# Experts' hidden rows with the experts innermost: bias in ScalarE's eviction, the mask as a VectorE product

**Trace summary.** The page is one execution under the profiler, slowest core; times in us unless marked ns, Lnnn a source line. Parts: engine busy times, 40 slices in busy tenths (PEclk is TensorE's granted clock), DMA queues, the critical chain, the costliest instruction groups (busy, mean ns, idle before and its releaser), DMA issues.

```text
span 90.5 us, 1758 instructions; the slowest of 8 cores (89.1 to 90.5 us)
## 1 busy us (share of the span) xinstructions
PE 83.3 (92%) x576; PEld 73.9 (82%) x576; DVE 62.4 (69%) x172; ACT 51.3 (57%) x125; POOL 35.4 (39%) x77
## 2 busy tenths in 40 slices
PE   4999999869949999889999999999999999999970
PEld 1358998668928888769999998999999989999960
DVE  1057635279975798995898895759998698484640
ACT  0514361499999996847785474547673622415410
POOL 7019990199997879057430006630000002000000
PEclk9999999999999999999999999999999999999999
DMA  0798998800000000000000000000001001000201
GB/s 0 186 340 184 325 304 300 295 33 0 0 4 7 0 0 0 0 0 7 0 0 0 0 0 0 7 0 0 0 0 58 0 11 58 0 0 0 65 0 58
DMA packets 2715, 5.07 MB, mean 56 GB/s; under 512 B 433, under 2 KB 1170, under 8 KB 2578
## 3 DMA queue, kind: packets, MB, share of 16 engines
q1 hardware_dynamic: 2416, 4.56, 16.5%
q10 hardware_dynamic: 290, 0.39, 1.5%
HBM read 4.43 MB, written 0.52 MB: 55 GB/s over the span
## 4 chain that ended last, share of the span: by engine, by line
PE 70%; DMA 14%; ACT 4%; SPq 3%; DVE 3%; issue 2%; DVEq 0%
DMA ew_raw<-in_expert_w 14%; PE bank L525 7%; PE bank L526 7%; PE bank L527 7%; PE bank L636 6%; PE bank L781 4%; PE bank L782 4%; PE bank L785 4%; PE bank L647 4%; PE bank L763 4%; PE bank L681 3%; PE bank L682 3%; PE bank L686 3%; PE bank L692 2%; PE bank L577 2%
## 5 line engine op out<-in xcount | busy, mean ns | idle before, releaser
L881 ACT ACTIVATE gact<-bank,gbias 128x256 f32<-128x256 f32 (+1 forms) x52 | 21.4, 493 | 10.8 <-PE bank L686 7.8
L901 ACT ACTIVATE hm_hi<-bank 128x512 fp32r<-128x512 f32 x16 | 9.2, 595 | 6.2 <-PE bank L527 5.5
L928 DVE SCALAR_TENSOR_TENSOR hm_lo<-bank,hm_hi 128x512 fp32r<-128x512 f32 x16 | 10.7, 685 | 1.6 <-ACT hm_hi L901 1.5
L449 POOL TENSOR_TENSOR x2T<-h_of_p,xT 128x64 f32<-128x64 f32 (+6 forms) x18 | 7.0, 413 | 12.2 <-DVE h_of_p L1029 12.2
L421 POOL TENSOR_TENSOR ve<-mv,eps 128x2 f32<-128x2 f32 x8 | 1.8, 227 | 20.6 <-DVE mv L937 20.6
L781 PE MATMUL bank<-hm_hi,ew_hi 128*128 128x256 f32 x32 | 8.9, 302 | 0.0
L525 PE MATMUL bank<-xn2T_hi,ew_hi 128*128 128x256 f32 x24 | 8.8, 365 | 0.0
L782 PE MATMUL bank<-hm_hi,ew_lo 128*128 128x256 f32 x32 | 8.2, 279 | 0.0
L887 ACT ACTIVATE tc<-cell 128x256 f32<-128x256 f32 (+1 forms) x15 | 6.4, 434 | 2.8 <-DVE cell L1003 2.1
L429 POOL TENSOR_TENSOR lw_lo<-lw_raw,lw_hi 128x256 fp32r<-128x256 f32 x10 | 7.9, 802 | 0.0
L636 PE MATMUL bank<-h_of_p,lw_whole 128*128 128x256 f32 x28 | 6.8, 382 | 1.2 <-DVE h_of_p L1029 1.2
(11 more groups left out here) (140 smaller groups left out, 240.1 us busy)
## 6 DMA issues: line engine op xcount, KB each, us to landing
lw_raw<-in_lstm_w SPq DMA_DIRECT2D x5, 256.0 KB, 11.5
ew_raw<-in_expert_w SPq DMA_DIRECT2D x1, 1040.0 KB, 12.8
x_nat<-in_x_nat SPq DMA_DIRECT2D x2, 256.0 KB, 4.8
lw_whole<-in_lstm_w SPq DMA_DIRECT2D x2, 256.0 KB, 7.4
xT<-in_xT SPq DMA_DIRECT2D x1, 512.0 KB, 9.3
out_x<-x_nat SPq DMA_DIRECT2D x4, 128.0 KB, 1.9
adj<-in_adjT ACTq DMA_DIRECT2D x1, 256.0 KB, 6.1
gw<-in_gnn_w ACTq DMA_DIRECT2D x1, 128.0 KB, 4.9
```

The source lines that it names most:

```text
L881: nc.scalar.activation(gact[:, BUFFER[k], q, 0:N], gate_ps(k, i, q), ACT.Tanh if q == G_ else ACT.Sigmoid, bias=gbias[:, b:b + 1]).then_in ...
L901: nc.scalar.activation(hm_hi[i % NHM][:, :], mid_bank(k, j)[:, :], ACT.Relu).then_inc(hm_hi_ready, 1)
L928: return nc.vector.scalar_tensor_tensor(out=dst, in0=src, scalar=0.0, in1=hi.bitcast(F32), op0=ALU.max, op1=ALU.subtract)
```

**Timings so far.**

| | us |
|---|---|
| time before, median of 3 runs | 92.02 (91.63 to 92.52) |
| span of the profiled execution, slowest core (core 6) | 90.5 |
| spans of the 8 cores | 89.1 to 90.5 |
| PE busy | 83.3 (92%) |
| DVE busy | 62.4 (69%) |
| ACT busy | 51.3 (57%) |
| POOL busy | 35.4 (39%) |

**Task.**

```python
x = x + gnn_lstm(layernorm(x))      # x: [32, 256, 128] float32
x = x + ffn(layernorm(x))

def gnn_lstm(x):
    h = relu(einsum('ts,bsh->bth', adj, x @ Wg0 + bg0))
    h = relu(einsum('ts,bsh->bth', adj, h @ Wg1 + bg1))
    for p in range(1, 5):           # windows of p tokens, an LSTM of p steps from a zero state
        nw = T // p
        last = lstm_last(Wih[p - 1], Whh[p - 1], bih[p - 1], bhh[p - 1], windows(h, p))
        h = h.at[:, arange(nw) * p + (p - 1), :].set(last)
    return h

def ffn(x):                         # 32 experts of 32 hidden rows, one expert for each token
    idx = argmax(x @ router_w.T + router_b)
    h = relu(x @ W1[idx] + b1[idx])
    return relu(h @ W2[idx] + b2[idx])
```

**Change tried.** Hidden rows are laid out experts innermost: the 128 partitions of a tile are 4 groups of 32 experts, so that the transposed one-hot, repeated four times, lines up with every tile. The load of W1 stays in the order of the source, and the split into high and low parts reads it with a stride; W2 is put into the new order by 32 DMAs of 16 KB. W1 and the router's weights are loaded ahead of it. The bias is now a column for each tile (`b1`), added by ScalarE as it evicts each half of a unit with the ReLU (Er). VectorE multiplies the result by the one-hot (Ek). ScalarE makes the high part (Em), GpSimd the low part in 13 of the 16 units, and VectorE in units 0, 2 and 3 of the last block. The 32 bias products are gone, and all first products are Ew. The order of the units is new on every engine.

```diff
--- before.py
+++ after.py
@@ -43,7 +43,6 @@
...
 BLOCK = BTILES * P
 QP = 2
-
-W1_AHEAD = [(0, 0), (0, 1), (NBLOCK - 1, 0), (NBLOCK - 1, 1)]
+NUNIT = 4
+
+LO_ON_DVE = [(NBLOCK - 1, 0), (NBLOCK - 1, 2), (NBLOCK - 1, 3)]
+
+
+def lo_until(k, j):
+
+    units = [(b, n) for b in range(k + 1) for n in range(NUNIT) if (b, n) <= (k, j)]
+    return sum(1 for u in units if (u in LO_ON_DVE) == ((k, j) in LO_ON_DVE))
...
 ORDER = {
     "PE":
-        "warm10 t0 gb wc t2 t1 u0 t3 u1 u2 y0 y1 y2 z0 u3 z2 z1 a0 a1 y3 X00 z3 X10 a2 a3 X20 X30 X40 X50 Et0 X41  "
-        "H41 Ex0 X51 El0 H51 Eo0 Ew00 Ew01 Eb00 Eb01 X60 Et1 Eb02 X61 H61 Eb03 Ex1 X62 El1 H62 Eq00 Eo1 Eq01 Eq02  "
-        "Eb10 X63 Eb11 X64 Et2 H64 Eb12 Eq03 X65 Ex2 H65 Eb13 El2 X66 H66 Eq10 Eo2 Eq11 Eq12 Eb20 Et3 Eq13 Eb21 Eq20  "
-        "Eb22 Ex3 Eq21 Eb23 El3 Ew31 Eq22 Ew30 Eo3 Eq23 Eb30 Eb31 Eb32 Eq30 Eb33 Eq31 Eq32 Eq33",
+        "warm10 t0 t1 wc t2 gb t3 u1 u0 u3 y1 y0 u2 z1 y3 z0 y2 a0 a1 z3 z2 X00 a2 X10 a3 X20 X30 X40 X50 Et0 X41 H41  "
+        "Ex0 X51 El0 H51 Ew00 Ew01 Ew02 Eo0 X60 Ew03 Et1 X61 H61 Ex1 Eq00 X62 El1 H62 Ew10 Eq01 Ew11 Eq02 Ew12 Eo1  "
+        "X63 Ew13 X64 Et2 H64 X65 Eq03 Ex2 H65 Ew20 El2 X66 H66 Eq10 Ew21 Eo2 Ew22 Eq11 Et3 Eq12 Eq13 Ew23 Ex3 Eq20  "
+        "El3 Ew30 Ew31 Ew32 Eo3 Eq21 Eq22 Eq23 Ew33 Eq30 Eq31 Eq32 Eq33",
     "ACT":
-        "load table t0 wc gb t1 t2 y0 t3 lw0 adj y1 y2 a0 ew0 ew1 a1 y3 ew2 G00 G10 a2 T00 T10 a3 lw1 G20 G30 T20  "
-        "T30 lw2 G40 hb0 T40 G50 eb hb1 T50 G41 Ex0 hb2 T41 hb3 lw3 G51 Eo0 T51 lw4 Em00 G60 T60 Em01 Em02 ew3 G61  "
-        "Ex1 T61 Em03 G62 Eo1 T62 Em10 G63 T63 G64 T64 Em11 Em12 Ex2 G65 Em13 T65 G66 Eo2 T66 Em20 Em21 Ex3 Em22  "
-        "Em23 Eo3 Em30 Em31 Em32 Em33",
+        "load table t0 wc t1 gb t3 lw0 t2 y1 y0 adj y2 y3 a0 a1 ew0 lw1 G00 T00 a2 G10 a3 T10 G20 G30 T20 T30 G40 eb  "
+        "hb0 hb1 T40 ew1 G50 ew2 lw2 T50 Ex0 G41 hb2 hb3 lw3 T41 G51 Er00 T51 Er01 lw4 Eo0 ew3 G60 T60 Er02 Er03 Em00  "
+        "Em01 G61 Ex1 Em02 T61 G62 Er10 T62 Em03 Er11 Eo1 G63 T63 Er12 Em10 G64 Er13 T64 Em11 Ex2 G65 Er20 T65 Em12  "
+        "G66 T66 Em13 Eo2 Er21 Er22 Em20 Em21 Ex3 Er23 Em22 Em23 Er30 Er31 Eo3 Er32 Em30 Em31 Er33 Em32 Em33",
     "DVE":
-        "ls0 ls1 ls3 ls2 u0 u1 u2 z0 u3 z1 a0 z2 eb0 a1 eb1 eb2 z3 C00 C10 a2 K00 a3 K10 eb3 C20 C30 K20 K30 eb4 C40  "
-        "Es0 K40 C50 En0 b1 K50 C41 Ex0 K41 Ep0 Eg0 Ec0 Er0 Eh0 C51 L41 K51 L51 Em00 Es1 C60 K60 L60 Em01 En1 Em02  "
-        "C61 Ex1 K61 L61 Ep1 Eg1 Ec1 Er1 Eh1 C62 Em03 K62 L62 C63 Em10 K63 L63 Es2 C64 En2 K64 L64 Em11 Em12 Ex2 C65  "
-        "Ef0 Ep2 K65 L65 Eg2 Ec2 Er2 Eh2 C66 K66 L66 Em13 Es3 Ef1 Em20 En3 Em21 Ex3 Em22 Ep3 Eg3 Ec3 Er3 Eh3 Em23  "
-        "Ef2 Em30 Em31 Em32 Em33 Ef3",
+        "ls1 ls0 ls3 u1 u0 u3 ls2 u2 z1 z0 a0 z2 z3 eb0 eb1 a1 C00 eb2 eb3 a2 C10 eb4 a3 K00 C20 K10 C30 K20 K30 C40  "
+        "Es0 K40 En0 C50 Ex0 K50 C41 Ep0 Eg0 Ec0 K41 Er0 L41 C51 Eh0 K51 L51 Ek00 Ek01 C60 Es1 K60 L60 En1 Ek02 Ek03  "
+        "C61 Ex1 K61 L61 Ep1 Eg1 Ec1 Er1 Eh1 C62 K62 L62 Ek10 Ek11 C63 K63 L63 Ek12 Es2 C64 En2 K64 L64 Ek13 Ex2 C65  "
+        "Ep2 Ef0 K65 L65 Eg2 Ec2 Er2 Eh2 C66 K66 L66 Ek20 Es3 Ek21 Ef1 En3 Ek22 Ex3 Ek23 Ep3 Eg3 Ec3 Er3 Eh3 Ek30  "
+        "Ek31 Ek32 Ef2 Em30 Ek33 Em32 Em33 Ef3",
     "Pool":
-        "const0 lp0 lp1 const1 lp2 gbias lp3 mask lw0a lw0b ew0a ew0b ew1a ew1b ew2a ew2b e10 lw1a lw1b e20 e11 e12  "
-        "e13 lw2a lw2b p0 hb0 hb1 e21 hb2 e22 hb3 e23 e30 e31 lw3a lw3b p1 ew3a lw4a e4 ew3b lw4b p2 p3",
+        "const0 const1 lp1 lp0 lp3 lw0a lw0b lp2 gbias e10 e11 e12 e20 e13 ew0a e21 e22 hb0 p0 ew0b hb1 ew1a lw1a  "
+        "lw1b lw2a ew1b ew2a lw2b lw3a lw3b ew2b hb2 hb3 e23 e30 e31 p1 Em00 lw4a Em01 lw4b ew3a ew3b Em02 Em03 e4  "
+        "Em10 p2 Em11 Em12 Em13 p3 Em20 Em21 Em22 Em23 Em31",
 }
...
+        lb_raw = sb("lb_raw", [P, 2 * 4 * MP])
+        b1 = sb("b1", [P, EQ])
+        eb_raw = sb("eb_raw", [3 * E, P + E])
 
...
-        b1_sel = sb("b1_sel", [4 * E, E, HE], BF16)
...
         mv1 = sb("mv1", [P, TILES, 2])
@@ -267,6 +273,7 @@
 
         NHM = 4
         hm_hi, hm_lo = ([t[:, n, :] for n in range(NHM)] for t in hi_lo("hm", [P, NHM, QP * BLOCK]))
+        hm = [t[:, 2 * n:2 * n + 2, :].rearrange("p b t -> p (b t)") for t in (x_t, u_s) for n in range(2)]
...
-        RB_AT = HE + P
+        RB_AT = P
         PIECE = E * HE // 2
+
+        def in_tiles(w, n, half, count):
+
+            c = slice(n * PIECE + half * 2 * P, n * PIECE + half * 2 * P + count * 2 * P)
+            return w[:, c].rearrange("p (j r e) -> p j r e", r=HE // EQ, e=E) if n < 2 else w[:, c]
+
+        def raw_tiles(n, half, count):
+
+            if n >= 2:
+                return in_tiles(ew_raw, n, half, count)
+            at = n * EQ // 2 + half * 2
+            return ew_raw[:, W1_AT:W1_AT + E * HE].rearrange("p (e r j) -> p j r e", r=HE // EQ, j=EQ)[:, at:at + 2 * count]
...
             sp.dma_start(xT[:, :], xT_d).then_inc(xT_loaded, 16)
-            sp.dma_start(ew_raw[:, :], expert_w_d).then_inc(ew_loaded, 16)
-            sp.dma_start(eb_raw[:, :], expert_b_d).then_inc(eb_loaded, 16)
+            sp.dma_start(ew_raw[:, W1_AT:W1_AT + E * HE], expert_w_d[:, 0:E * HE]).then_inc(w1_loaded, 16)
+            sp.dma_start(ew_raw[:, R_AT:R_AT + E], expert_w_d[:, 2 * E * HE:2 * E * HE + E]).then_inc(w1_loaded, 16)
+            sp.dma_start(eb_raw[:, :], expert_b_d[:, HE:HE + P + E]).then_inc(eb_loaded, 16)
+            sp.dma_start(b1[:, :], expert_b_d[0:E, 0:HE].rearrange("e (r j) -> r e j", j=EQ)).then_inc(b1_loaded, 16)
             for p in (3, 4):
                 load_weight(sp, f"ih{p}").then_inc(lw_loaded[p - 1], 16)
                 load_weight(sp, f"hh{p}").then_inc(lw_loaded[p - 1], 16)
+            w2_v = expert_w_d[:, E * HE:2 * E * HE].rearrange("(i r j) (t d) -> r t i j d", i=P // HE, j=EQ, d=P)
+            for r in range(HE // EQ):
+                for t in range(EQ):
+                    sp.dma_start(ew_raw[r * E + t * P // HE:r * E + (t + 1) * P // HE, W2_AT:W2_AT + E * HE], w2_v[r, t]).then_inc(w2_loaded, 16)
...
-                c = slice(n * PIECE + half * 2 * P, n * PIECE + half * 2 * P + 2 * P)
                 if n == 0 and half == 0:
                     nc.gpsimd.tensor_tensor(router[:, 1, :], ew_raw[:, R_AT:R_AT + E], router[:, 0, :].bitcast(F32), ALU.subtract)
-                nc.gpsimd.tensor_tensor(ew_lo[:, c], ew_raw[:, c], ew_hi[:, c].bitcast(F32), ALU.subtract).then_inc(ew_lo_made, 1)
-
...
+                nc.gpsimd.tensor_tensor(in_tiles(ew_lo, n, half, 1), raw_tiles(n, half, 1), in_tiles(ew_hi, n, half, 1).bitcast(F32), ALU.subtract).then_inc(ew_lo_made, 1)
...
+
+            def hidden_lo(k, j):
+
+                i = k * NUNIT + j
+                pool.wait_ge(hm_hi_ready, i + 1)
+                nc.gpsimd.tensor_tensor(hm_lo[i % NHM][:, :], hm[i % NHM], hm_hi[i % NHM][:, :].bitcast(F32), ALU.subtract)\
+                    .then_inc(hm_lo_pool, 1)
...
                 if k == NBLOCK - 1:
                     pe.wait_ge(gate_done[REST], gates_until(REST, len(STREAMS[REST]) - 1, O_))
                 elif i >= 2:
-                    pe.wait_ge(hm_lo_ready, i - 1)
+                    pe.wait_ge(mid_read, i - 1)
...
                     pe.wait_ge(xn2T_lo_ready, k + 1)
                     for n in range(QP):
-                        nc.tensor.matmul(out[n], ew_hi[:, w[n]], xn2T_lo[:, cols(k)], start=False, stop=False, skip_group_check=True)
-                elif kind == "b":
-
-                    pe.wait_ge(b1_made, 1)
-                    pe.wait_ge(ohT_ready, k + 1)
-                    ahead = (k, j) in W1_AHEAD
-                    if not ahead:
-                        pe.wait_ge(ew_lo_made, (j * QP * P + QP * P - 1) // (2 * P) + 1)
-                        mid_is_free(k, i)
-                    for n in range(QP):
-                        o = mid_bank(k, j)[:, n * BLOCK:n * BLOCK + BLOCK]
-                        e = slice((j * QP + n) * EPT, (j * QP + n) * EPT + EPT)
-                        w = slice(W1_AT + (j * QP + n) * P, W1_AT + (j * QP + n) * P + P)
-                        mm = nc.tensor.matmul(o, b1_sel[:, e, :].rearrange("p e h -> p (e h)"), ohT[:, cols(k)],
-                                              start=not ahead, stop=ahead, skip_group_check=ahead)
-                        if not ahead:
-                            mm = three(o, ew_hi[:, w], ew_lo[:, w], xn2T_hi[:, cols(k)], xn2T_lo[:, cols(k)], False, True)
+                        mm = nc.tensor.matmul(out[n], ew_hi[:, w[n]], xn2T_lo[:, cols(k)], start=False, stop=True, skip_group_check=True)
                     mm.then_inc(mid_ready, 1)
                 else:
...
                         pe.wait_ge(eb_cat_made, 3)
-                        nc.tensor.matmul(o, eb_cat[:, HE:HE + P], ohT[0:3 * E, cols(k)], start=True, stop=False)
+                        pe.wait_ge(ohT_ready, k + 1)
```

(91 more changed lines are left out.)

**After the run.** New time over old: 1.186, so slower.

The kernel takes 109.1 us (median of 4 runs, 108.4 to 109.4) where the one before takes 91.8 us: 1.186 times the time (95% interval 1.180 to 1.193). The profiled execution has a span of 107.6 us and took 109.4 us. The forecast was 90.4 us, in a range of 88.5 to 93.2 us.

The account below looks back on a forecast made before the run. The prediction took saturated TensorE to set the pace where the change acts. From 92.0 us it took 4.2 for the bias products and 0.5 for the start, added about 3 for ScalarE's queue and last units: 90.4 us, range 88.5 to 93.2.

Parts of the forecast that it names:

- GpSimd has room: Beside the experts' products: GpSimd, busy 0.87 of 10 us, takes the low part in 13 of 16 units, about 1.6 us each.
- VectorE stays as it was: In each unit of hidden rows: VectorE's 685 ns pass gives way to a mask taken as 0.6 us, its load unchanged.
- TensorE sets the pace, and the bias products are worth 4.2 us: Between 60 and 70 us TensorE is saturated; removing 32 bias products at 0.13 us each saves 4.2 us.
- The start: Chain's 12.84 us wait for the experts' weights: W1 alone and W2 late gain at most 1 us, 0.5 in the sum.
- The 3 us for ScalarE: Added to the sum: about 3 us for TensorE waiting on ScalarE's fuller queue and for the longer last units.
- the rival: ScalarE becomes the limit, five LSTM steps each start over 1 us later, about 94 us; slower by over 1%: chance 0.24.
- The longer way of a unit: From a unit's first products to its second: grows from about 0.6 to about 2.1 us, with other products kept between.

**Why the prediction was wrong.**

**The main cause: GpSimd's low parts of the hidden rows.** The change gives GpSimd 13 passes over 512 columns with both inputs in SBUF. While one of them runs, a VectorE pass with both inputs in SBUF does not get on: a 340-column product of the LSTM step took 1.55 us instead of 0.51 us and ended 0.36 us behind GpSimd's end. These products are the recurrence, which sets the time up to its last step. With those 13 passes cut to 8 columns (and the weights' low parts early in both) the kernel took 95.9 us instead of 107.2 us, so they are worth 11.3 us, the larger part of the 17 (8.4 to 9.4 us by the three other times of the kernel with short low parts, 97.8 to 98.8 us). Part of it is the wait itself: 13 such passes put idle into the kernel before, where nobody reads their output, made it 97.8 instead of 92.1 us, 5.7 us slower. No step of GpSimd is in the chain that ended last there, and VectorE's share of that chain rose from 3% to 23%. The rest of the 11.3 us is put down to what follows, and its parts were not measured apart: the slower steps leave holes in TensorE's row, its granted clock falls to half behind them, a unit's second products have GpSimd's 1.5 us ahead of them, and so have GpSimd's own steps of the experts' LayerNorm (in the chain one of them waits until 73.17 us for a low part of 1.75 us).

**"GpSimd has room."** This step failed, and it is the one that made the kernel slower: the effect of GpSimd's passes on VectorE was put at nothing. The forecast took GpSimd's 0.87 us in 10 as room and priced the low part at 1.6 us, which was right (1.5 us). It did not ask what the passes do to VectorE. The trace of before showed it: VectorE's first products of the LSTM, while GpSimd made low parts of weights, took 0.83 and 0.61 us for 256 columns instead of 0.42 us. These two, and GpSimd's two passes beside them (start us, us):

```profile
23.72 1.72 POOL L429 TENSOR_TENSOR lw_lo<-lw_raw,lw_hi 128x256 fp32r<-128x256 f32 x2
...
24.03 0.83 DVE L997 TENSOR_TENSOR cell<-gact 128x256 f32<-128x256 f32 x1
25.12 0.61 DVE L997 TENSOR_TENSOR cell<-gact 128x256 f32<-128x256 f32 x1 [0.26 <-ACT gact L881]
```

**"VectorE stays as it was."** This step failed too: VectorE's busy time went from 62.4 to 76.9 us. It lost 16 low parts and got 16 masks and 3 low parts. Low parts for masks is nearly an even trade in work, but not in operands: the low parts of before read one input from PSUM (685 ns, beside GpSimd too), the masks read both from SBUF, and took 885 and 948 ns. With GpSimd's low parts cut short the masks still took about 755 ns, where the forecast had 0.6 us.

**"TensorE sets the pace, and the bias products are worth 4.2 us."** This step failed as well, and it would have put the sum some 2.8 us too low without any collision. Taking all 32 bias products out of the kernel before gave 1.4 us (92.6 to 91.1 us, ratio 0.986, interval 0.977 to 0.996), not 4.2. Its TensorE shows 10.00 us busy in the 10 us from 60 to 70 us because its order fills the gaps of the recurrence with the experts' products. The last three steps take 4.8, 4.8 and 4.6 us from tanh to tanh with the bias products and 4.6 us each without, and the last tanh came only 0.4 us earlier. Only products behind the last step count in full, and 16 of the 32 lie there. A busy share of 100% in the window did not show which of that work was on the path.

**The start.** Half a microsecond was to be won there, as the first expert weights come alone. The gain came and was lost again: the first tanh of all starts at 19.7 us instead of 21.8 us (1.4 us earlier by the mean of the eight cores), the fifth at 27.9 instead of 28.2 us, but the first of the last LSTM stream at 47.2 instead of 42.6 us, 4.6 us later. As a term of the sum the step failed. The chain's wait for a load at the start did not go, it passed on: from the experts' weights, there at 17.0 us, to the weights of the third LSTM, there at 17.8 us, whose high part now stands ahead of the first gates in ScalarE's order. And GpSimd now makes most of the weights' low parts between 26 and 40 us, beside the steps of the first LSTM streams, instead of from 18 us on. Putting them early won back 2 us of the time (109.1 to 107.2 us). With the hidden rows' low parts and masks cut short as well, the first tanh still came 3.5 us late (46.1 against 42.6 us, on a core with 0.977 of the clock; its cores with 0.99 or more had it at 43.1 to 44.8 us, the cores before at 41.2 to 42.6 us), and the kernel took 95.6 us.

No run took these 3 us apart, but two places show in that kernel's trace. The fifth tanh starts at 30.2 us instead of 28.2 us: ScalarE begins the gates ahead of it 1.1 us later (27.6 against 26.6 us), and three copies of the experts' biases (1.0 us), which stood behind this tanh, now stand ahead of it. And the last stream's first step takes 6.9 us from tanh to tanh instead of 5.5 us, with two VectorE products of 340 columns at 1.06 and 1.05 us beside GpSimd's last low parts of the experts' weights: a rest of the same collision.

**The 3 us for ScalarE, and the rival.** ScalarE got 12.8 us more work (51.3 to 64.1 us), where 13 to 16 us were forecast, and is 60% busy. The rival was that ScalarE becomes the limit and delays the dependent steps; the steps did come late, but behind VectorE: between the first and the second tanh of the last stream ScalarE waited 2.7 us for VectorE's `cell`. The longer way of a unit is not the main cause either: with only the low parts cut short it was all still there, and the kernel took 95.9 us. Masks cut to 8 columns changed the time by 0.3 us (95.9 to 95.6 us), and the span of the cores with 0.99 of the clock or more by 1.2 us (93.2 to 92.0 us).

**What the clock adds is bounded, not shown.** The matmuls are the same 544 in the changed kernel and in the one with early weights and short low parts. TensorE is busy for 89.3 us in the first, with three stretches at the lower of its two levels (1.2 and 2.4 GHz; granted 0.50 in one), and for 81.7 us in the second, all at full clock. So at most 7.6 us of the 17 can have come through the clock, and only as a consequence, since the clock was full on all cores in the 95.9 us run, where the GpSimd passes are cut short. Products of zeros in two gaps did not lift it (109.5 us), so its own share stays open. In the changed kernel TensorE stood idle for 2.7 us before 42.2 us, and its 340-column products from 43.7 us on took 0.28 us each from start to start, where they take 0.15 us at full clock. The Trainium skill ("TensorE: Matmul & The Clock Gate", section "HAM oscillation — how this bites in real kernels") describes this pattern, work that comes at half rate behind a wait; the trace agrees in kind.

**What to carry to other kernels.**

Before work moves to an idle GpSimd, list the VectorE passes that will run beside it and where their inputs lie: passes with both inputs in SBUF wait for a GpSimd pass that reads SBUF, passes with an input in PSUM do not. A full TensorE in front of a recurrence may be full of filler; measure the pitch of the dependent steps (here 4.6 us from tanh to tanh) and count only what lies in it or behind it. Where work must move, move it behind the last dependent step, and test the move first with idle passes in the old kernel, which here took one short edit and showed 5.7 us of the loss.

**What the runs showed of the hardware.**

- A VectorE pass with both inputs in SBUF that meets a GpSimd pass of 128x512 is not slowed in proportion. It ends a fixed time behind GpSimd's end, whatever was left of GpSimd's pass, and that time goes by VectorE's own columns: 0.36 to 0.38 us for 340 columns (six cases in the changed kernel and in the one with idle passes), 0.27 to 0.29 us for 256 (five cases), 0.55 us for 512 (three cases).
- The wait goes both ways. A GpSimd pass of 128x512 that meets no such VectorE pass under way took 1.26 to 1.30 us; where it began during one, it took 1.42 to 1.75 us and ended 1.14 us behind that pass's end (six cases in the changed kernel).
- A bf16 product of 8 columns between fp32r products of 256 columns saves little against one of 256 columns: 0.48 us for the four either way, and 1.1 us of TensorE's busy time for all 32 (83.3 to 82.2 us). Left out, all 32 took 3.6 us of TensorE's busy time with them (83.3 to 79.7 us), 0.11 us each.
- 13 products of zeros in the changed kernel's gaps, behind which TensorE still waited 2.2 us and 1.9 us, left the granted clock at 0.50 and 0.51 in the stretches after them.
